# Adaptive layer norm block on one Trainium2 core: reciprocal roots of the later norms as exp(-0.5 ln x) on ScalarE instead of a square root there and a reciprocal on VectorE

## The chip, the core and the metric

One core of one Trainium2 chip runs the whole program: TensorE (PE, with its weight loads shown as PEld), VectorE (DVE), ScalarE (ACT), GpSimd (POOL) and SyncE (SP), and the DMA queues. The metric is the device time of one execution in microseconds. Before the change it is 1487.86 us, the median of three runs (1487.08, 1487.86 and 1491.67). A profiled execution took 1492.2 us, 4.3 us more than the median.

## What is computed

The input x has 8 batches of 512 tokens of 128 features, in float32. Cut to what matters here:

```python
h = layernorm(x) * (1 + ca) + sa                  # early norm, not touched
x = x + ga * linear_attention(h)                  # unit q and k, exp features, causal sums
h = layernorm(x) * (1 + cb) + sb                  # (x - m) / sqrt(var + 1e-5): "deviation"
xn = h / sqrt(mean(h * h) + 1e-5) * gamma1        # "rms_root"
attn_out = softmax_attention(xn) @ o_w + o_b + xn # 16 heads of 64, rope, causal
an = attn_out / sqrt(mean(attn_out**2) + 1e-5) * gamma2    # "t_root"
aff = softmax(an @ router_w + router_b)           # 31 experts, the best 3 are taken
x = x + gb * (gelu shared expert + 3 routed experts + an + attn_out)
```

The three roots with a name in quotes are what the change is about. Each is taken for a batch at a time, from a tile of 128 partitions by 4 numbers (one number for each of the batch's 512 tokens).

## The kernel before

The program runs in four stages, each closed by a barrier of all engines.

**Set-up and the first norm** (to about 125 us). A table of shift and scale rows is made, then a loop over the batches makes q, k and v. Its square roots (L665, L680) stay as they are.

**Linear attention** (about 125 to 500 us). `AUNITS` is 64 units of work: for a unit n, `unit_of(n)` gives the batch (8 units each, two halves of heads) and the token tile t = n % 4. In a unit TensorE multiplies k and q features, VectorE masks the product (L1534), TensorE applies it to v and to the running state, ScalarE copies the turned k features (`save_kT`, L736) and the output (`save_o`, L743) out of PSUM, and VectorE divides (`divide`, L1555 to L1557, once for each unit). Features for later halves are made on the way: VectorE takes a minimum (`clip_above`, L1522), ScalarE an exponential (`feature_exp`, L730) and GpSimd a maximum (`clip_below`, L542, L544). The second layer norm and the rms norm of batch b ride along in fixed units, set by the constants of L331 and by `norm_at(n, first)`, which is b when n = first + 8 b: statistics at unit 9 + 8 b, the roots at 10 + 8 b (`N_ROOT`), the first and second half of the norm on VectorE at 11 + 8 b and 12 + 8 b, squares with a sum on ScalarE at 13 + 8 b, and the scaling by the rms at 21 + 8 b. On ScalarE unit n = 10 + 8 b ends with `deviation(b)` (L703) and, if b is above 0, `rms_root(b - 1)` (L720); on VectorE `norm_first` and `norm_scale` begin with a reciprocal (L1576, L1591). So batches 0 to 6 have their deviation inside the loop; batch 7's, the rms roots of batches 6 and 7 and their norms stand behind the loop (L781 to L790, L1620 to L1627), in a stretch where the engines mostly follow one another. GpSimd and VectorE share the work of splitting the weights there (L562, L1626).

**Softmax attention and routing** (about 500 to 1249 us). `UNITS` is 64 units, one for each pair of heads of a batch. In each, TensorE projects, multiplies q and k, turns the probabilities (L1195) and multiplies them with v; VectorE takes row minima (L1651), rotates (L1637) and scales the context (`scale_context`, L1679, once a unit); ScalarE takes exponentials with row sums (`exp_p`, L803), copies turned probabilities out of PSUM (`save_pt`, L808) and saves projections (`save_raw`, L816). The routing of batch b rides along at units given by L364: squares with sums and the root at 13 + 8 b (`T_SQUARE`; L828 and `t_root`, L832), then `make_an` on VectorE at 14 + 8 b, which begins with a reciprocal (L1706), the turn at 15 + 8 b, logits, an exponential (`gate_exp`, L846), the choice of experts and the sending of rows. Within unit u the root comes after the last `exp_p` of the unit and before `save_pt(u, 2)` and `exp_p(u + 1, 0)`. Batches 0 to 6 are done inside the loop.

**Routing of the last batch, experts and the end** (from about 1249 us). Batch 7's squares, `t_root`, logits and choice come between two barriers while GpSimd sends the rows of batch 6 with 12 indirect DMAs (L630), then 12 more for batch 7 once VectorE has its destinations (L1763). Then come the experts, whose first use of Gelu is prepared at L905, and the output.

All waits are semaphores written by hand: `act.wait_ge(sem, n)` holds ScalarE's queue until the count is reached, `.then_inc` raises it at the end of the instruction. `link(ins, sem, at)` on VectorE raises a semaphore and waits for it, so that the next instruction reads what this one wrote. Besides the ACTIVATE instructions, ScalarE executes ACT_TABLE_LOAD instructions. The kernel's source has none; they are put in when the program is built.

Of the kernel before, what the change touches and what calls it, by code (L numbers as in the profile page):

```python
# [24 lines left out]
ACT = mybir.ActivationFunctionType  # L25
# [3 lines left out]
D = 128  # L29
NB, SEQ = 8, 512  # L30
TB = SEQ // P
# [60 lines left out]
def build_block(nc, a, out):  # L92
    ctx = ExitStack()
    with ctx:
        def sb(name, shape, dt=F32, where=ctx):
            return where.enter_context(nc.sbuf_tensor(name, shape, dt))

        def sem(name):
            return ctx.enter_context(nc.semaphore(name))
# [23 lines left out]
        t_ms = sb("t_ms", [P, TB])  # L123
# [9 lines left out]
        root2s, neg_s, wfeat, eps_col = (small[:, i:i + 1] for i in range(4))  # L133
# [61 lines left out]
        mv = sb("mv", [P, NT, 2], where=wa)  # L195
        std = sb("std", [P, NT], where=wa)
        ms = sb("ms", [P, TT], where=wa)
# [103 lines left out]
        def unit_of(n):  # L301

            s, t = divmod(n, TB)
            return s, s // HALF, s % HALF, t

        def clipped_in(n):

            s, _, _, t = unit_of(n)
            f = 2 * s + (3, 3, 4, 4)[t]
            return [(f, c) for c in ((0, 1), (2, 3))[t % 2]] if f < 2 * SETS else []  # L310
# [5 lines left out]
        def states(n):  # L316
# [8 lines left out]
        a3_dve, a3_var, a3_std, a3_ms, a3_rms, xn_ready, xnT_done, xnT_saved, ao_set = (  # L325
            sem("a3_" + n) for n in ("dve", "var", "std", "ms", "rms", "xn_ready", "xnT_done", "xnT_saved",
                                     "ao_set"))
# [3 lines left out]
        N_STATS, N_ROOT, N_FIRST, N_SECOND, N_SQUARE, N_SCALE, N_TURN, N_BIAS = 9, 10, 11, 12, 13, 21, 22, 23  # L331

        def norm_at(n, first):

            b, r = divmod(n - first, HALF * TB)
            return b if r == 0 and 0 <= b < NB and n < AUNITS else None
# [4 lines left out]
        h2_ready = sem("a3_h2_ready")  # L341
# [307 lines left out]
        def _(act):  # L649
            act.wait_ge(ld_mod, 32)  # L650
            nc.scalar.activation(c_e[:], c_t[:], ACT.Exp, scale=-1.0).then_inc(su_exp, 1)
            for n in range(2 * NB):
                b, half = divmod(n, 2)
# [42 lines left out]
            norms(NB - 1)  # L696
            save_qk(NB - 1)

            def deviation(b):
                act.wait_ge(a3_var, b + 1)  # L700
                if b:
                    act.wait_ge(h2_ready, b)
                nc.scalar.activation(std[:, 0:TB], mv[:, 0:TB, 1], ACT.Sqrt, bias=eps_col).then_inc(a3_std, 1)  # L703

            def norm_squares(b):
                act.wait_ge(h2_ready, b + 1)
# [6 lines left out]
                    m = nc.scalar.activation(slab_x[:, (b * TB + t) * P:(b * TB + t + 1) * P], ao_all[:, b * TB + t, :], ACT.Square,  # L713
                                             accum_out=ms[:, at:at + 1])
                m.then_inc(a3_ms, 1)

            def rms_root(b):
                act.wait_ge(a3_ms, b + 1)
                m = ms[:, b % 2 * TB:(b % 2 + 1) * TB]
                nc.scalar.activation(m, m, ACT.Sqrt, bias=eps_col, scale=1.0 / D).then_inc(a3_rms, 1)  # L720

            def save_xn(b, turned):
                act.wait_ge(xnT_done, b + 1)
# [2 lines left out]
            def feature_exp(f, c):  # L726
                s, is_q = divmod(f, 2)
                act.wait_ge(min_done, f * HP + c + 1)
                e = (kf, qf)[is_q][:, s % HALF, c]
                nc.scalar.activation(e, e, ACT.Exp, bias=neg_s).then_inc(exp_done, 1)  # L730
# [24 lines left out]
            for n in range(AUNITS):  # L755
                s, b, j, t = unit_of(n)
                clips = clipped_in(n)
                if t % 2 == 1:
                    for f, c in clips[:1]:
                        feature_exp(f, c)  # L760
                if turned_in(n) is not None:
                    save_att(turned_in(n))
                if n + 1 < AUNITS:
                    save_kT(n + 1)
                if norm_at(n, N_TURN) is not None:
                    save_xn(norm_at(n, N_TURN), bank[4])
                if t % 2 == 0:
                    for f, c in clips[:1]:
                        feature_exp(f, c)
                save_o(n)  # L770
                for f, c in clips[1:]:
                    feature_exp(f, c)
                if norm_at(n, N_ROOT) is not None:
                    deviation(norm_at(n, N_ROOT))
                    if norm_at(n, N_ROOT):
                        rms_root(norm_at(n, N_ROOT) - 1)
                if norm_at(n, N_SQUARE) is not None:
                    norm_squares(norm_at(n, N_SQUARE))
            act.wait_ge(ld_wqkv, 16)
# [2 lines left out]
            act.wait_ge(x1_done, NB)  # L782
            act.wait_ge(w_split, 1)
            nc.scalar.activation(w_hl[:, 0].bitcast(F32R), w_src, ACT.Copy).then_inc(w_split, 1)
            deviation(NB - 1)
            rms_root(NB - 2)
            norm_squares(NB - 1)
            rms_root(NB - 1)
            save_xn(NB - 2, bank[0])
            save_xn(NB - 1, bank[1])  # L790
            def x_high(b):
# [37 lines left out]

            def t_root(b):  # L830
                act.wait_ge(t_msd, (b + 1) * TB)
                nc.scalar.activation(t_ms[:], t_ms[:], ACT.Sqrt, bias=eps_col, scale=1.0 / D).then_inc(t_rms, 1)  # L832

            def square_in(u, t):
                b = batch_at(u, T_SQUARE)
# [94 lines left out]
            for i in range(STEPS):  # L930
# [5 lines left out]
                for t in range(tiles_in(i)):  # L936
                    m = nc.scalar.activation(hid[:, i % 2, t * P:(t + 1) * P], bank[2 + i % 2][:, t * P:(t + 1) * P], ACT.Gelu,  # L937
                                             bias=w_in[:, i % RING, t, 2 * P:WROW])
# [450 lines left out]
        def _(dve):  # L1389
            v = nc.vector  # L1390

            def link(ins, s, at):

                ins.then_inc(s, 1)
                dve.wait_ge(s, at)
# [10 lines left out]
            n = 4  # L1406
# [155 lines left out]
            in_norm = count_from(1)  # L1562
# [9 lines left out]
                m.then_inc(a3_var, 1)  # L1572

            def norm_first(b):
                dve.wait_ge(a3_std, b + 1)
                link(v.reciprocal(std[:, 0:TB], std[:, 0:TB]), a3_dve, next(in_norm))  # L1576
                for t in range(TB):
                    m = v.scalar_tensor_tensor(ao_all[:, b * TB + t, :], x_all[:, b * TB + t, :], mv[:, t, 0:1], mod_all[:, b, 4, :],
                                               ALU.subtract, ALU.mult)
                link(m, a3_dve, next(in_norm))  # L1580
# [5 lines left out]
                m.then_inc(h2_ready, 1)  # L1586

            def norm_scale(b):
                dve.wait_ge(a3_rms, b + 1)
                m4 = ms[:, b % 2 * TB:(b % 2 + 1) * TB]  # L1590
                link(v.reciprocal(m4, m4), a3_dve, next(in_norm))  # L1591
                for t in range(TB):
                    m = v.scalar_tensor_tensor(ao_all[:, b * TB + t, :], ao_all[:, b * TB + t, :], m4[:, t:t + 1], rows[:, R_G1:R_G1 + D],
                                               ALU.mult, ALU.mult)
                m.then_inc(xn_ready, 1)
# [91 lines left out]
            step = count_from(1)  # L1687
# [14 lines left out]
                link(v.tensor_scalar(filled, const[:, C_EIOTA:C_EIOTA + NE], float(ROWS), None, ALU.mult), t_dve, next(step))  # L1702

            def make_an(b, an=None):
                dve.wait_ge(t_rms, b + 1)
                link(v.reciprocal(t_ms[:], t_ms[:]), t_dve, next(step))  # L1706
                for t in range(TB):
                    m = v.scalar_tensor_tensor(t_rows[:, b % 2, t, 0:D] if an is None else an[:, t], ao_all[:, b * TB + t, :], t_ms[:, t:t + 1],
                                               rows[:, R_G2:R_G2 + D], ALU.mult, ALU.mult)
                m.then_inc(an_ready, 1)  # L1710
# [270 lines left out]
```

## Time and profile before

| | |
|---|---|
| median of three runs | 1487.86 us |
| the profiled execution | 1492.2 us |
| its span | 1490.4 us |
| TensorE busy | 1206.6 us, 81% of the span |
| VectorE busy | 1082.5 us, 73% |
| GpSimd busy | 909.2 us, 61% |
| ScalarE busy | 862.5 us, 58% |
| chain that ended last | PE 40%, DVE 21%, POOL 14%, issue 13%, ACT 7% |

The profiled execution's own time is 1.8 us more than its span; what lies outside the span is not seen in the trace. "Busy" is time in which an engine executes; the chain that ended last follows the work back from the last instruction, each step to what released it. "Granted clock" of TensorE is a share of its full speed, 1.00 being 2.4 GHz and 0.50 being 1.2 GHz.

A row of busy time by stretch gives the stretch's start and end and its length, then for PE, PEld, DVE, ACT and POOL the busy time with the number of instructions, then the granted clock, the busy share of the DMA engines and their GB/s; the row "sum" is over all stretches asked for. The stretch of unit n ends where unit n's instruction of that line begins.

### The profile page before, as it was taken

The numbers are of one execution on the slowest core, as the hardware profiler recorded it, in microseconds if no ns is written. First come the engines' busy times: TensorE is split into PE (matmuls) and PEld (weight loads), VectorE is DVE, ScalarE is ACT, GpSimd is POOL, SyncE is SP. The second block draws the span as 40 slices with busy tenths as digits, with TensorE's granted clock in tenths as the row PEclk, the third lists the DMA queues.
The fourth block names the chain that finished last, engine by engine and source line by source line (L and its number), as shares of the span: only waits on it lengthen the run. The fifth ranks groups of instructions, "written<-read, shape, count | busy, mean of one in ns | idle before, by whom it ended". The sixth has DMA issues, their size and how long they took to land.

```text
span 1490.4 us, 31287 instructions
## 1 busy us (share of the span) xinstructions
PE 1206.6 (81%) x10362; PEld 841.5 (56%) x10362; DVE 1082.5 (73%) x2986; ACT 862.5 (58%) x2115; POOL 909.2 (61%) x722
## 2 busy tenths in 40 slices
PE   4884988878887499999999999999999984478840
PEld 2343656555555266666666666666666653366740
DVE  7763777777776588887988889888888875243435
ACT  3343445554554378887787877878777783132310
POOL 0225866677772465655577585766857665477773
PEclk8675999999999599999999999999999997698985
DMA  9999970000001122322223232332233221576737
GB/s 330 409 410 408 386 97 2 2 2 2 2 4 42 31 73 68 85 75 71 72 78 82 75 90 67 89 81 74 81 81 84 72 67 46 156 234 198 212 112 232
DMA packets 143915, 178.14 MB, mean 120 GB/s; under 512 B 23569, under 2 KB 106033, under 8 KB 143633
## 3 DMA queue, kind: packets, MB, share of 16 engines
q1 hardware_dynamic: 127728, 153.37, 33.8%
q0 software_dynamic: 7104, 14.66, 2.8%
q10 hardware_dynamic: 8928, 8.16, 1.9%
q8 instruction: 84, 1.38, 0.4%
q14 instruction: 71, 0.57, 0.1%
HBM read 58.98 MB, written 87.78 MB: 98 GB/s over the span
## 4 chain that ended last, share of the span: by engine, by line
PE 40%; DVE 21%; POOL 14%; issue 13%; ACT 7%; DMA 3%; SPq 1%; DVEq 0%; POOLq 0%; ACTq 0%
PE bank L947 29%; POOL y_rows L639 6%; PE pt_banks L1195 5%; PE pt_banks L947 3%; DVE slab_q L1651 2%; DVE work L1522 2%; POOL x_rows L630 1%; DVE sq_qkn L1534 1%; POOL k_hl L582 1%; DVE q_hl L1642 1%; DVE slab_q L1637 1%; POOL x_rows L596 1%; PE bank L1016 1%; PE bank L1075 1%; ACT angles L736 1%
## 5 line engine op out<-in xcount | busy, mean ns | idle before, releaser
L576 POOL TENSOR_TENSOR slab_k<-slab_q 128x512 f32<-128x512 f32 x128 | 210.8, 1666 | 198.5 <-DVE slab_q L1637 198.4
L1651 DVE CUSTOM_DVE_ANT_0 slab_q<-bank,const 128x128 f32<-128x128 f32 (+2 forms) x384 | 181.5, 509 | 86.9 <-PE bank L947 84.6
L808 ACT ACTIVATE slab_v<-pt_banks 128x256 f32<-128x256 f32 (+3 forms) x256 | 180.1, 703 | 109.0 <-PE pt_banks L1195 104.3
L803 ACT ACTIVATE slab_q<-slab_q,low 128x128 f32<-128x128 f32 (+2 forms) x384 | 219.1, 574 | 10.1 <-DVE low L1651 9.8
L1637 DVE TENSOR_TENSOR slab_q<-slab_k,rope 128x1024 f32<-128x1024 f32 x128 | 161.3, 1261 | 3.6 <-DMA slab_k<-slab_k 3.4
L542 POOL TENSOR_SCALAR work<-work,small 128x512 f32<-128x512 f32 x64 | 129.4, 2022 | 52.0 <-ACT work L730 49.2
L947 PE MATMUL bank<-slab_v,mod_store 128*64 128x512 f32 (+3 forms) x1024 | 152.0, 439 | 9.8 <-issue 9.8
L947 PE MATMUL bank<-k_hl,q_hl 64*128 64x256 f32 (+2 forms) x1152 | 153.3, 371 | 7.9 <-POOL k_hl L582 6.7
L1195 PE MATMUL pt_banks<-const,slab_q 128*128 128x128 f32 x1024 | 152.0, 281 | 4.7 <-ACT slab_v L808 4.7
L639 POOL DMA_INDIRECT y_rows<-slab_v,slab_q x126 | 122.6, 973 | 52.1 <-issue 37.5
L1195 PEld LDWEIGHTS pt_banks<-const,slab_q 128*128 128x128 f32 x1024 | 110.8, 141 | 43.4 <-issue 23.8
L947 PEld LDWEIGHTS bank<-slab_v,mod_store 128*64 128x64 f32 x1024 | 69.7, 136 | 93.2 <-issue 82.2
L544 POOL TENSOR_SCALAR kf<-kf 128x512 f32<-128x512 f32 x64 | 95.2, 1488 | 43.2 <-ACT kf L730 39.8
L947 PEld LDWEIGHTS bank<-k_hl,q_hl 64*128 64x128 f32 x1152 | 89.8, 188 | 47.1 <-issue 33.8
L947 PE MATMUL bank<-x_hl,w_hl 128*128 128x512 f32 x384 | 107.8, 416 | 6.0 <-POOL x_hl L569 3.6
L816 ACT ACTIVATE slab_k<-bank,cols 128x512 f32<-128x512 f32 x128 | 87.3, 682 | 40.6 <-DVE slab_q L1637 36.0
L582 POOL TENSOR_TENSOR q_hl<-slab_k,q_hl 128x512 fp32r<-128x512 f32 x64 | 90.3, 1410 | 24.8 <-DVE q_hl L1642 24.8
L937 ACT ACTIVATE slab_k<-bank,w_in 128x128 f32<-128x128 f32 x126 | 36.1, 368 | 119.0 <-PE bank L947 119.0
L1534 DVE TENSOR_TENSOR sq_qkn<-pt_banks,const 128x512 f32<-128x512 f32 x128 | 81.8, 680 | 14.7 <-PE pt_banks L947 14.5
L596 POOL DMA_INDIRECT x_rows<-t_rows,dest x72 | 78.3, 1088 | 21.9 <-issue 16.5
L947 PE MATMUL pt_banks<-work,kf 64*128 64x128 f32 x1024 | 81.2, 302 | 8.3 <-POOL work L542 7.7
L582 POOL TENSOR_TENSOR k_hl<-slab_k,k_hl 128x512 fp32r<-128x512 f32 x64 | 82.6, 1291 | 0.0
(300 smaller groups left out, 2658.1 us busy)
## 6 DMA issues: line engine op xcount, KB each, us to landing
x_rows<-slab_x SPq DMA_DIRECT2D x5, 13000.0 KB, 80.5
slab_k<-slab_k SPq DMA_DIRECT2D x512, 64.0 KB, 2.1
mod_store<-inv_rows SPq DMA_DIRECT2D x128, 128.0 KB
w_in<-w_rows SPq DMA_DIRECT2D x64, 128.5 KB
slab_q<-x_rows SPq DMA_DIRECT2D x126, 65.0 KB
w_in<-w_rows ACTq DMA_DIRECT2D x62, 128.5 KB
w_rows<-in_w SPq DMA_DIRECT2D x2, 2048.0 KB, 53.0
picks<-y_rows SPq DMA_DIRECT2D x4, 768.0 KB, 4.7
```

Source lines behind the costliest of these rows:

```text
L542: nc.gpsimd.tensor_scalar(qf[:, s % HALF, c], qf[:, s % HALF, c], EXP_LOW, wfeat, ALU.max, ALU.mult).then_inc(qw_ready, 1)
L544: nc.gpsimd.tensor_scalar(kf[:, s % HALF, c], kf[:, s % HALF, c], EXP_LOW, None, ALU.max).then_inc(kf_ready, 1)
L576: nc.gpsimd.tensor_tensor((q_rot, k_rot)[which][:, u % 2, :], part[:, 2 * which, :], part[:, 2 * which + 1, :], ALU.add).then_inc((q_ready ...
L582: nc.gpsimd.tensor_tensor(hl[:, 1].bitcast(F32R), (q_rot, k_rot)[which][:, u % 2, :], hl[:, 0], ALU.subtract).then_inc(qk_lo, 1)
L639: nc.gpsimd.indirect_dma_start(y_rows, bass.IndirectOffsetOnAxis(slot_id[:, r, t:t + 1].bitcast(U32), 0), y_sb[:, r, t, :], None).then_inc ...
L803: nc.scalar.activation(pr, pr, ACT.Exp, bias=low[:, t, h:h + 1], scale=-1.0, accum_out=rsum[:, u % 2, t, h:h + 1]).then_inc(p_exp, 1)
L808: nc.scalar.activation(pt[:, :, 0:t + 1, t * P:(t + 1) * P], pt_banks[:, :, 0:(t + 1) * P].rearrange("p h (k q) -> p h k q", q=P), ACT.Cop ...
L947: return nc.tensor.matmul(o, l, r, start=start, stop=stop, **kw)
L1195: m = nc.tensor.transpose(bank[5 + h][:, k * P:(k + 1) * P], prob[t][:, h, k * P:(k + 1) * P], ident)
L1534: v.tensor_tensor(att_w[:, n % 2, par], bank[5 + par][:].rearrange("p (c q) -> p c q", q=P), mask_a.unsqueeze(1).to_broadcast([P, HP, P]), ...
L1637: v.tensor_tensor(part[:, k, :], raw[:, k, :], rope[:], ALU.mult).then_inc((q_part, k_part)[which], 1)
L1651: v.tensor_tensor_reduce(out=prob[t][:, h, :], in0=bank[3 + h][:, score_cols(t)], in1=mask_b[:, SEQ - n:SEQ], scale=1.0, scalar=3e38, op0= ...
```

## The change

The functions `deviation` and `rms_root` become one, `roots`. For each root the square root and VectorE's reciprocal are replaced by a logarithm and an exponential of minus half of it, both on ScalarE, the second waiting for the first. Where two roots are taken together the two logarithms come first, then the two exponentials. Semaphore counts double where two instructions raise them. The early norms and the other reciprocals are left alone.

```diff
-            def deviation(b):
-                act.wait_ge(a3_var, b + 1)
-                if b:
-                    act.wait_ge(h2_ready, b)
-                nc.scalar.activation(std[:, 0:TB], mv[:, 0:TB, 1], ACT.Sqrt, bias=eps_col).then_inc(a3_std, 1)
+            def roots(dev, rms):
+                if dev is not None:
+                    act.wait_ge(a3_var, dev + 1)
+                    if dev:
+                        act.wait_ge(h2_ready, dev)
+                    nc.scalar.activation(std[:, 0:TB], mv[:, 0:TB, 1], ACT.Ln, bias=eps_col).then_inc(a3_std, 1)
+                if rms is not None:
+                    act.wait_ge(a3_ms, rms + 1)
+                    m = ms[:, rms % 2 * TB:(rms % 2 + 1) * TB]
+                    nc.scalar.activation(m, m, ACT.Ln, bias=eps_col, scale=1.0 / D).then_inc(a3_rms, 1)
+                if dev is not None:
+                    act.wait_ge(a3_std, 2 * dev + 1)
+                    nc.scalar.activation(std[:, 0:TB], std[:, 0:TB], ACT.Exp, scale=-0.5).then_inc(a3_std, 1)
+                if rms is not None:
+                    act.wait_ge(a3_rms, 2 * rms + 1)
+                    nc.scalar.activation(m, m, ACT.Exp, scale=-0.5).then_inc(a3_rms, 1)
...
-            def rms_root(b):
-                act.wait_ge(a3_ms, b + 1)
-                m = ms[:, b % 2 * TB:(b % 2 + 1) * TB]
-                nc.scalar.activation(m, m, ACT.Sqrt, bias=eps_col, scale=1.0 / D).then_inc(a3_rms, 1)
...
-                    deviation(norm_at(n, N_ROOT))
-                    if norm_at(n, N_ROOT):
-                        rms_root(norm_at(n, N_ROOT) - 1)
+                    roots(norm_at(n, N_ROOT), norm_at(n, N_ROOT) - 1 if norm_at(n, N_ROOT) else None)
...
-            deviation(NB - 1)
-            rms_root(NB - 2)
+            roots(NB - 1, NB - 2)
             norm_squares(NB - 1)
-            rms_root(NB - 1)
+            roots(None, NB - 1)
...
             def t_root(b):
                 act.wait_ge(t_msd, (b + 1) * TB)
-                nc.scalar.activation(t_ms[:], t_ms[:], ACT.Sqrt, bias=eps_col, scale=1.0 / D).then_inc(t_rms, 1)
+                nc.scalar.activation(t_ms[:], t_ms[:], ACT.Ln, bias=eps_col, scale=1.0 / D).then_inc(t_rms, 1)
+                act.wait_ge(t_rms, 2 * b + 1)
+                nc.scalar.activation(t_ms[:], t_ms[:], ACT.Exp, scale=-0.5).then_inc(t_rms, 1)
...
             def norm_first(b):
-                dve.wait_ge(a3_std, b + 1)
-                link(v.reciprocal(std[:, 0:TB], std[:, 0:TB]), a3_dve, next(in_norm))
+                dve.wait_ge(a3_std, 2 * b + 2)
...
             def norm_scale(b):
-                dve.wait_ge(a3_rms, b + 1)
+                dve.wait_ge(a3_rms, 2 * b + 2)
                 m4 = ms[:, b % 2 * TB:(b % 2 + 1) * TB]
-                link(v.reciprocal(m4, m4), a3_dve, next(in_norm))
...
             def make_an(b, an=None):
-                dve.wait_ge(t_rms, b + 1)
-                link(v.reciprocal(t_ms[:], t_ms[:]), t_dve, next(step))
+                dve.wait_ge(t_rms, 2 * b + 2)
```

## Rows read from the trace of the kernel before

**Rows 1.** Groups of ScalarE's instructions: table loads, `busy us, mean ns | idle before`.

```profile
L803 ACT ACT_TABLE_LOAD x8 | 10.3, 1283 | 0.1
L832 ACT ACT_TABLE_LOAD x8 | 10.3, 1283 | 0.1
...
L730 ACT ACT_TABLE_LOAD x7 | 9.0, 1283 | 5.3 <-DVE kf L1522 5.2
L703 ACT ACT_TABLE_LOAD x7 | 9.0, 1283 | 0.1
...
L846 ACT ACT_TABLE_LOAD x1 | 1.3, 1283 | 0.0
```

**Rows 2.** ScalarE's timeline around a routing root, unit 29: start us, us.

```profile
845.64 0.19 ACT L803 ACTIVATION_READ_ACCUMULATOR slab_q<-slab_q,low 128x1 f32 x1
845.85 1.28 ACT L832 ACT_TABLE_LOAD   x1
847.14 0.30 ACT L832 ACTIVATE t_ms<-t_ms,small 128x4 f32<-128x4 f32 x1
847.35 0.79 ACT L808 ACTIVATE slab_v<-pt_banks 128x768 f32<-128x768 f32 x1
848.16 1.28 ACT L803 ACT_TABLE_LOAD   x1
```

**Rows 3.** Busy time by stretch, `divide` to `divide`: units 11, 19, ..., 51.

```profile
417.33:422.53 5.20, 3.26 (x56) 2.34 (x54) 3.22 (x7) 4.80 (x8) 3.39 (x4) 0.97 0.02 3
sum 31.32, PE 22.73 PEld 16.20 DVE 19.53 ACT 28.80 POOL 20.64; mean PE 3.79 PEld 2.70 DVE 3.26 ACT 4.80 POOL 3.44
```

**Rows 4.** The same: units 15, 23, ..., 55 (same tile, no root).

```profile
224.19:227.89 3.70, 3.20 (x56) 2.27 (x56) 3.22 (x8) 2.72 (x5) 3.35 (x4) 1.00 0.00 0
...
sum 22.52, PE 19.50 PEld 13.96 DVE 19.36 ACT 15.74 POOL 21.04; mean PE 3.25 PEld 2.33 DVE 3.23 ACT 2.62 POOL 3.51
```

**Rows 5.** The same: units 12, 20, ..., 52, behind those of rows 3.

```profile
380.11:385.63 5.52, 4.40 (x67) 2.83 (x64) 4.74 (x14) 2.31 (x4) 2.43 (x2) 1.00 0.00 0
422.53:429.05 6.52, 6.16 (x72) 3.81 (x70) 4.74 (x14) 1.79 (x4) 2.70 (x2) 0.76 0.00 1
sum 36.74, PE 33.14 PEld 20.55 DVE 28.42 ACT 11.79 POOL 15.57; mean PE 5.52 PEld 3.43 DVE 4.74 ACT 1.97 POOL 2.60
```

**Rows 6.** Chain that ended last, around the roots of unit 26.

```profile
287.71 1.28 ACT L703
...
289.51 1.28 ACT L730
...
290.80 0.72 ACT kf L730
```

**Rows 7.** Busy time by stretch, `scale_context` to `scale_context`: units 13, 21, ..., 53.

```profile
662.37:674.78 12.41, 10.56 (x79) 7.45 (x77) 9.24 (x26) 11.34 (x28) 5.29 (x5) 1.00 0.32 81
...
sum 76.02, PE 65.87 PEld 46.39 DVE 59.91 ACT 68.60 POOL 42.10; mean PE 10.98 PEld 7.73 DVE 9.98 ACT 11.43 POOL 7.02
```

**Rows 8.** The same: units 30, 35 (no root) and 61 (the last).

```profile
856.44:867.35 10.91, 10.70 (x79) 7.26 (x77) 9.95 (x33) 8.40 (x23) 9.12 (x8) 1.00 0.33 92
...
912.93:924.13 11.20, 10.80 (x78) 7.18 (x77) 10.18 (x36) 8.39 (x23) 6.25 (x5) 1.00 0.26 67
...
1207.65:1219.80 12.15, 8.98 (x73) 6.32 (x72) 10.13 (x30) 10.30 (x26) 6.97 (x7) 1.00 0.18 46
```

**Rows 9.** Timelines of GpSimd and VectorE behind the attention loop.

```profile
484.49 4.49 POOL L562 TENSOR_TENSOR w_hl<-slab_v,w_hl 128x2048 fp32r<-128x2048 f32 x1 [11.22 <-ACT w_hl L784]
...
484.84 5.07 DVE L1578 SCALAR_TENSOR_TENSOR ao_all<-x_all,mv,mod_store 128x128 f32<-128x128 f32 x4
...
493.40 0.17 DVE L1591 RECIPROCAL ms<-ms 128x4 f32<-128x4 f32 x1
```

**Rows 10.** Timeline of GpSimd, going from batch 6 to batch 7.

```profile
1264.22 0.96 POOL L630 DMA_INDIRECT x_rows<-rows_end,dest  x1 [0.30 <-issue]
1265.93 0.96 POOL L630 DMA_INDIRECT x_rows<-rows_end,dest_end  x1 [0.75 <-DVE dest_end L1763]
```

## The prediction

> **What bounds the kernel now.** I read the groups of ScalarE's instructions first. Thirty-one of its table loads stand in the stages behind the first norm: 8, 8, 7 and 7 at four lines and one at L846; each takes 1283 ns [rows 1]. They come in pairs: one so that the square root can run, one so that the exponentials can go on [rows 2]. The question is which of them hold up the end, as ScalarE is busy for only 58% of the span. So I cut both attention stages at an instruction that comes once a unit and compared units with a root to units without.
>
> In linear attention the six stretches that hold a root with both loads take 31.32 us together [rows 3]; the six at the same tile position without one take 22.52 us [rows 4]. VectorE works the same in both (19.53 and 19.36 us), so it is not its work that makes the difference; ScalarE is busy for 28.80 of the 31.32 us. The chain that ended last goes through both loads [rows 6]. The stretch behind shows something else: of six, four are like the one of 6.52 us at a granted clock of 0.76, and two like the one of 5.52 us at 1.00 [rows 5]. The fall comes after TensorE was busy for only 3.26 of 5.20 us, behind ScalarE's loads [rows 3]; in the root-free stretches TensorE is busy for 3.20 of 3.70 us and the clock is 1.00 [rows 4].
>
> In softmax attention TensorE is the bound: it is busy for 10.80 of the 11.20 us of a root-free unit [rows 8]. In the six units with a root it is busy for 65.87 of 76.02 us while ScalarE fills 68.60 [rows 7]: for that moment ScalarE is the bound.
>
> **The change, part by part.**
>
> Table loads. If one table set holds logarithm and exponential, ScalarE goes into the linear attention with one load (one of the 7 at L730 stays), and the other 30 go: 6 at L730, 7 at L703, 8 at L832, 8 at L803 and the one at L846 [rows 1]. That is 30 times 1.283 us, 38.5 us of ScalarE's time. Only what lies on the path counts.
>
> Added instructions. Nothing shows a logarithm. The nearest rows are the square root of the same 128x4 tile, 0.30 us [rows 2], which I take for both new ones; nothing excludes a logarithm as dear as the 0.72 us of a 128x512 exponential [rows 6], and none below the 0.19 us of the shortest row [rows 2]. Of neighbours 0.2 us is seen at the pitch (847.14 to 847.35). A pair of roots goes from two instructions to four, 0.4 us and some 0.1 us for the wait on ScalarE's own result; a single root from one to two, 0.3 us. Behind the waiting exponential stands all of ScalarE's queue: feature exponentials, or `save_pt(u, 2)`. So the loads' 2.57 us become 2.1 to 2.3 us of net relief. Both new self-waits are for an instruction just issued, so nothing else can hold them. The wait for `a3_ms` now stands ahead of the deviation's exponential, but that sum was made five units earlier.
>
> Linear attention, units 11 to 51. Excess over the root-free stretch: 31.32 - 22.52 = 8.8 us. The relief of 2.1 us is more than the 1.5 us of excess per unit, so I take all of it. Bounds: 5 us, if the added instructions at their dearest take their part back, and 8.8.
>
> The clock. If TensorE no longer stands still there, the stretch behind should run like the two at 5.52 us: 36.74 - 6 x 5.52 = 3.6 us [rows 5]; bounds 0 and 3.6. The seventh root, unit 58, has only one load, as no feature exponential comes behind it (7 loads at L730, one of them at the start) [rows 1]; I count 0, with 1.3 us as its upper bound.
>
> Softmax attention. A root-free unit leaves TensorE 0.4 us idle [rows 8]. With that, the six root units would take 65.87 + 6 x 0.4 = 68.3 us, 7.7 us less; the last root's, unit 61, I give the same 1.3 us (bounds 0 and 2.2, the relief): 9.0. Something is paid back: the unit behind a root's is 10.91 us now against 11.20 [rows 8], as it starts with other engines ahead. That is 0.3 each, some 1.5 us. Net 7.5 us. Bounds: 12.3 (all of TensorE's idle 10.15 and 2.2 for the last), and 4. What is late next there is TensorE itself.
>
> Reciprocals. Twenty-four of 0.17 us leave VectorE [rows 9]. In the loops TensorE or the chain across engines sets the pace: 0.
>
> Behind the attention loop no load stands in the path (the square root's set is there already). VectorE's four operations of L1578 take 5.07 us, beside a GpSimd operation of 4.49 us that began before them, and most of that is waiting for it: 0.3 us more for the first root is covered by it. The second has VectorE at L1591 only at 493.40 [rows 9]. I take 0; without that cover it would be 0.3 us twice.
>
> The last batch's root loses a load that VectorE waited for, 1.28 us. But GpSimd is still sending batch 6's rows, one every 1.27 us, until 1264.22 + 0.96 = 1265.2 us, and goes on to batch 7 at 1265.93 [rows 10]. Its sends set the end there: 0. Without that cover it would be 1.3 us, again more gain.
>
> Sum: 8.8 + 3.6 + 7.5 = 19.9 us. On the profiled execution that is 1492.2 - 19.9 = 1472.3 us; I set it against the median, 4.3 us lower: 1487.9 - 19.9 = 1468.0 us.
>
> One rule against the trace: the load row is followed by its user 0.01 us later, and the row before it ends 0.02 us ahead of it, so a switch is 1.28 us here [rows 2]. The Trainium skill, "ScalarE: Activation LUTs", section "What ACT_TABLE_LOAD costs", adds a drain of about 1380 ns to every switch, 2.66 us in all; no such gap is in these rows. By that figure 30 loads would be 80 us of ScalarE's time, yet the sum would not move, as it goes by the stretches' excess.
>
> **Rivals.**
>
> *Logarithm and exponential are in different sets as built, slower.* The trace tells only that the square root and the exponential are not taken from one set; of the logarithm it tells nothing. Then every root still has two loads, now both ahead of its exponential. In linear attention each of six roots costs some 0.45 us more (2.8 us), the seventh has a second load and 0.5 us, of which I take half: 0.9. Behind the loop there would be four loads where there is none: the first two hidden beside GpSimd's 4.49 us [rows 9], the second two on the path, 2.57 + 0.3 less the reciprocal's 0.2: 2.7. Softmax attention: 7 x 0.3 = 2.1. The last root: 1.28 + 0.3 - 0.2 = 1.4, now on the path, since VectorE's destinations are what GpSimd's next send is put down to [rows 10]. Sum 9.9 us: 1498 us. It decides from the first load that is there between a logarithm and its exponential. For it: nothing in the source asks for a set, and the exponential had one of its own before. Against it: nothing in the trace either. I give it 0.27.
> By the Trainium skill, "ScalarE: Activation LUTs", section "Table sets: the hidden batching unit", a logarithm followed by an exponential is one load, from a set that has both; "ScalarE activation tables: per-element evaluation and per-set limits", section "Table sets in the compiler and the runtime", says that loads are placed by the greedy longest run. That speaks for my forecast. The first page's section "Same chain, other wiring" also tells of a logarithm made of two table sets and two full instructions, which speaks for this rival. No row here shows either.
>
> *Loads gone, but little comes of it.* The clock stays where it is (0 for 3.6), and in softmax attention the relief is given back in the next units (3 for 7.5): 8.8 + 3 = 11.8 us, 1476 us. For it: unit 30's 10.91 us against 11.20 shows that such payback exists. Against it: the root-free stretches hold 1.00 [rows 4]. Chance 0.16.
>
> *Nothing comes of it*: another wait ends last wherever the loads did, 1486 us. The chain [rows 6] speaks against it. Chance 0.06.
>
> **How the numbers follow.** 0.51 for the forecast, 1468, whose own range by the bounds is 1462 (8.8 + 3.6 + 1.3 + 12.3 = 26.0 us) to 1479 (5 + 0 + 4 = 9 us). About 0.3%, 4.5 us, is what a measurement of this kernel can tell from no change. Faster: 0.51 + 0.16 = 0.67; within: 0.06; slower: 0.27. As the slower rival has more than 2 in 10, the range has to reach into it, to just above its 1498; the forecast's last microsecond is cut: 1463 to 1499.
>
> **What would show it.** Right: no load at L832, L703's place or L803, one at L730 (by its new line), in all 30 fewer; stretches of units 11 to 51 at about 3.8 us with the clock at 1.00, those behind at 5.5; routing-root units at about 11.4. GpSimd's first send of batch 7 still near 16 us behind its first of batch 6. Wrong: any load between a logarithm and its exponential, which is the slower rival at once; or loads gone with the root units still at 12.7, which would mean that the squares, not the loads, hold TensorE up; or a clock below 0.8 behind the roots as before, which takes 4 us off the gain.

## The result: 0.6% slower, by the rival and not by the forecast

The changed kernel takes 1498.61 us (median of 20 runs, 1494.18 to 1507.12), the kernel before, run 20 times beside it, 1490.27 us (1480.69 to 1498.77). The ratio is 1.0064 with a 95% interval of 1.0044 to 1.0085. Here and below the ratio is not simply the quotient of the two medians, which is 1.0056 here. The forecast was 1468.0 us, faster; the time is that of the rival with two table sets, 1498 us. The profiled execution of the changed kernel took 1502.67 us, 4 us above its median, so its stages show somewhat more loss than a usual run has.

The first thing to look at is the groups of ScalarE's instructions in the profile of the changed kernel: table loads with their lines, then the instructions themselves (busy us, mean ns | idle before).

```profile
L704 ACT ACT_TABLE_LOAD x8 | 10.3, 1283 | 0.1
L711 ACT ACT_TABLE_LOAD x8 | 10.3, 1283 | 0.1
L835 ACT ACT_TABLE_LOAD x8 | 10.3, 1283 | 0.1
L837 ACT ACT_TABLE_LOAD x8 | 10.3, 1283 | 0.1
...
L704 ACT ACTIVATE std<-mv,small 128x4 f32<-128x4 f32 x8 | 2.4, 298 | 0.1
...
L711 ACT ACTIVATE std<-std 128x4 f32<-128x4 f32 x8 | 1.6, 206 | 0.1
...
L736 ACT ACT_TABLE_LOAD x1 | 1.3, 1283 | 5.3 <-DVE kf L1527 5.3
L708 ACT ACT_TABLE_LOAD x1 | 1.3, 1283 | 0.0
L714 ACT ACT_TABLE_LOAD x1 | 1.3, 1283 | 0.0
```

L704 is the logarithm and L711 the exponential of the deviation, L835 and L837 those of the routing root. Where two roots are taken together, L708 and L714 follow L704 and L711 without a load of their own; standing alone behind the loop they have one each. So every logarithm, or pair of logarithms, has a load, and every exponential or pair of exponentials behind it has one too. What was 31 loads [rows 1] is now 35. Of those at the feature exponentials only the first is left (L736) and of those at `exp_p` none, since each root now ends in a set that serves the exponential. A logarithm takes 298 ns and the exponential behind it 206 ns; the square root took 0.30 us [rows 2].

The timeline of ScalarE and TensorE around the same kind of place as [rows 2], here unit 45 of the changed kernel (start us, us, engine line op; in square brackets the engine's idle time before, in us, and what ended it):

```profile
1033.84 1.28 ACT L835 ACT_TABLE_LOAD   x1
...
1035.13 0.30 ACT L835 ACTIVATE t_ms<-t_ms,small 128x4 f32<-128x4 f32 x1
...
1035.45 1.28 ACT L837 ACT_TABLE_LOAD   x1
1035.53 0.27 PE L1208 MATMUL bank<-const,rinv 128*8 128x128 f32 x1
...
1036.74 0.21 ACT L837 ACTIVATE t_ms<-t_ms 128x4 f32<-128x4 f32 x1
1036.85 0.79 ACT L811 ACTIVATE slab_v<-pt_banks 128x768 f32<-128x768 f32 x1
...
1037.70 1.97 PE L1200 MATMUL pt_banks<-const,slab_q 128*128 128x128 f32 x8 [1.90 <-ACT slab_v L811]
...
1039.32 1.63 PE L952 MATMUL bank<-w_hl,x_hl 128*128 128x512 f32 x3
```

In [rows 2] the copy that TensorE waits for (`save_pt`, L808, now L811) stood between the two loads; now it stands behind both. TensorE is held for 1.90 us. Its next eight transposes then take 1.97 us; in the kernel before the same eight take 1.09:

```profile
1030.28 1.09 PE L1195 MATMUL pt_banks<-const,slab_q 128*128 128x128 f32 x8 [0.39 <-ACT slab_v L808]
1031.13 0.94 PE L947 MATMUL bank<-w_hl,x_hl 128*128 128x512 f32 x3
```

Busy time by stretch (length; PE, PEld, DVE, ACT, POOL; granted clock) tells why: the stand-still, the 3.3 us behind it, the rest of the unit.

```profile
1035.80:1037.70 1.90, 0.00 (x1) 0.01 (x1) 1.90 (x3) 1.89 (x4) 0.99 (x1) 1.00 0.01 2
1037.70:1041.00 3.30, 3.30 (x13) 2.55 (x13) 0.19 (x2) 2.58 (x7) 2.55 (x2) 0.50 0.30 90
1041.00:1046.22 5.22, 5.22 (x40) 3.32 (x41) 3.62 (x10) 3.45 (x11) 2.79 (x3) 0.99 0.38 94
```

Behind the stand-still the granted clock is 0.50, the lower level of 1.2 GHz, for some 3 us. The root units of softmax attention as a whole (units 45 and 53, and the sum of 13, 21, ..., 53), to be held against [rows 7]:

```profile
1031.71:1046.22 14.51, 12.54 (x82) 8.80 (x81) 9.70 (x31) 11.77 (x29) 6.62 (x6) 0.88 0.28 74
1124.39:1137.34 12.95, 10.98 (x81) 7.58 (x81) 9.70 (x31) 11.54 (x29) 6.63 (x6) 1.00 0.26 68
sum 85.08, PE 73.06 PEld 49.31 DVE 56.84 ACT 69.91 POOL 40.42; mean PE 12.18 PEld 8.22 DVE 9.47 ACT 11.65 POOL 6.74
```

Unit 53 shows what a root unit costs when the clock does not fall: 12.95 us, 0.23 more than the 12.72 before. Five of these six fell to 0.88 and took 14.17 to 14.51 us. The first of the six, unit 13, is shorter in both kernels: it went from 12.41 to 14.17 us. TensorE's timeline in unit 53 has the same stand-still, and the transposes behind it at the upper level:

```profile
1130.38 1.09 PE L1200 MATMUL pt_banks<-const,slab_q 128*128 128x128 f32 x8 [1.90 <-ACT slab_v L811]
```

The two executions by stage, cut at the same instructions (first and last `divide`, first and last `scale_context`):

| us | before | changed |
|---|---|---|
| to the first `divide` | 155.7 | 156.7 |
| linear attention | 321.7 | 319.0 |
| between the stages | 59.2 | 60.7 |
| softmax attention | 704.0 | 714.5 |
| from there to the end of the span | 249.9 | 249.6 |

Softmax attention lost 10.6 us, the stretch between the stages 1.5, and linear attention gained 2.7. The seven root units of softmax attention went from 88.2 to 99.0 us together, and its last unit from 10.4 to 12.1, at a clock of 0.72; the units right behind a root became 1.5 us shorter in sum. So 1.7 us of the 10.6 are not in a root unit at all: the clock of the last unit fell in this execution and in that of `one_load` below, and in none of the others, and why is not shown.

Two of these differences are small beside what single executions show of themselves. The stretch to the first `divide`, in which all kernels here do the same work, took between 149.2 and 157.7 us in the ten profiled executions. The stretch between the stages took 60.3 us in `routing_only`, where nothing in it was changed, so of its 1.5 us only some 0.4 is more than that.

### The profile page after: what moved, and what is told of

It is laid out like the page before. It is cut to its first block, busy times and chain, and to the rows that moved or that the text cites. A ratio compares the mean times of both kernels' runs of the same rounds, so it can differ in the third digit from the quotient of the medians.

```text
span 1500.6 us, 31291 instructions
## 1 busy us (share of the span) xinstructions
PE 1217.4 (81%) x10362; PEld 848.3 (57%) x10362; DVE 1070.6 (71%) x2962; ACT 871.2 (58%) x2143; POOL 909.0 (61%) x722
## 4 chain that ended last, share of the span: by engine, by line
PE 40%; DVE 21%; POOL 14%; issue 14%; ACT 8%; DMA 2%; SPq 1%; DVEq 0%; POOLq 0%; ACTq 0%
PE bank L952 30%; POOL y_rows L639 7%; PE pt_banks L1200 5%; PE pt_banks L952 2%; DVE work L1527 2%; DVE slab_q L1654 1%; POOL k_hl L582 1%; DVE q_hl L1645 1%; POOL x_rows L596 1%; DVE sq_qkn L1539 1%; ACT angles L742 1%; DVE slab_q L1640 1%; PE bank L1080 1%; PE bank L1021 1%; POOL slab_k L576 1%
## 5 line engine op out<-in xcount | busy, mean ns | idle before, releaser
L811 ACT ACTIVATE slab_v<-pt_banks 128x256 f32<-128x256 f32 (+3 forms) x256 | 180.2, 704 | 116.3 <-PE pt_banks L1200 110.2
L952 PE MATMUL bank<-slab_v,mod_store 128*64 128x512 f32 (+3 forms) x1024 | 155.5, 446 | 1.3 <-issue 1.3
L1539 DVE TENSOR_TENSOR sq_qkn<-pt_banks,const 128x512 f32<-128x512 f32 x128 | 81.9, 681 | 14.5 <-PE pt_banks L952 14.2
```

Source lines behind the costliest of these rows:

```text
L811: nc.scalar.activation(pt[:, :, 0:t + 1, t * P:(t + 1) * P], pt_banks[:, :, 0:(t + 1) * P].rearrange("p h (k q) -> p h k q", q=P), ACT.Cop ...
L952: return nc.tensor.matmul(o, l, r, start=start, stop=stop, **kw)
L1539: v.tensor_tensor(att_w[:, n % 2, par], bank[5 + par][:].rearrange("p (c q) -> p c q", q=P), mask_a.unsqueeze(1).to_broadcast([P, HP, P]), ...
```

## The experiments

**Theories.** A: the loads between logarithm and exponential make it slower, and loads were on the path before too, so that without them the forecast would hold. B: the added instructions and self-waits (ScalarE's waits for its own logarithm) cost the time. A1 and C: what counts of the loads is where they stand: two ahead of the copy hold TensorE 1.9 us, and most of the loss is the clock that falls behind that stand-still. B1, B2 and D are their rivals, named with the runs.

**1. One explicit load of a set that has both.**

```diff
+            nc.scalar.preload_act_table_set("natural_log_exp_and_others")
             act.wait_ge(su_dve, SU_STEPS)
             act.wait_ge(su_sin, 3)
```

> The changed kernel with one explicit table load of the set that holds both logarithm and exponential, ahead of the first feature exponential. Theory A (the loads between logarithm and exponential are what made it slower, and the loads were on the path before too): behind this one load no table load is left until Gelu's, 34 fewer than in the changed kernel; the root units of linear attention (11, 19, ..., 51) take about 3.8 us, those behind them 5.5 at a clock of 1.00, the root units of softmax attention about 11.4; the whole is some 20 us below the kernel before, ratio 0.984 to 0.989. Rival B (the added instructions and the waits on ScalarE's own results cost the time, the loads are hidden): the loads go, but the time stays at or above that of the kernel before, ratio 1.00 to 1.006.

1468.34 us (median of 6; 1464.12 to 1475.15), ratio 0.9873, 0.9843 to 0.9903. The groups of ScalarE's instructions show three loads in set-up, this one and Gelu's, and nothing else:

```profile
L755 ACT ACT_TABLE_LOAD x1 | 1.3, 1283 | 0.0
L911 ACT ACT_TABLE_LOAD x1 | 1.3, 1283 | 0.1
```

Busy time by stretch, as in [rows 3], [rows 5] and [rows 7] (sums of units 11 to 51, of 12 to 52, then units 21 and the sum of 13 to 53 of softmax attention):

```profile
sum 25.67, PE 22.65 PEld 16.20 DVE 19.55 ACT 15.21 POOL 20.67; mean PE 3.77 PEld 2.70 DVE 3.26 ACT 2.53 POOL 3.44
...
sum 32.96, PE 27.06 PEld 17.31 DVE 28.07 ACT 13.44 POOL 15.22; mean PE 4.51 PEld 2.89 DVE 4.68 ACT 2.24 POOL 2.54
...
739.60:750.91 11.31, 11.04 (x82) 7.61 (x81) 10.28 (x31) 8.97 (x27) 6.24 (x5) 1.00 0.29 76
...
sum 66.96, PE 65.41 PEld 45.31 DVE 60.14 ACT 53.81 POOL 37.37; mean PE 10.90 PEld 7.55 DVE 10.02 ACT 8.97 POOL 6.23
```

Theory A holds and B falls: with the same logarithms, exponentials and self-waits the kernel is 21.5 us below the kernel before by the medians (1489.82 us for the latter beside it) and 19 us by the ratio, and 28 to 30 us below the changed one. The forecast was right that the loads are on the path and right on the size of the whole gain, though not on its parts, as told below; its assumption that the kernel as built would have one load for both functions was wrong. One expectation did not hold: units 11 and 19 took 5.30 us, not 3.8, in this execution:

```profile
202.31:207.62 5.31, 4.81 (x60) 3.46 (x58) 3.32 (x8) 2.38 (x5) 3.58 (x4) 0.71 1.22 156
...
285.38:289.14 3.76, 3.26 (x58) 2.33 (x56) 3.23 (x7) 2.57 (x7) 3.37 (x4) 1.00 0.02 4
...
294.65:300.42 5.77, 5.77 (x85) 4.55 (x82) 4.38 (x13) 1.90 (x4) 5.31 (x4) 0.75 0.01 3
```

There is no load in the first of these, and yet its clock is 0.71; the third is unit 29, two behind the root's unit 27, at 0.75 and 0.5 us over the 5.23 of such units at 1.00. In linear attention the clock still falls in five of the first six batches, only in other units. That sheds light on the kernel before as well. In two of its six batches the clock fell in the root's own stretch, units 19 and 43:

```profile
244.76:250.03 5.27, 4.76 (x58) 3.32 (x56) 3.32 (x8) 4.87 (x8) 3.46 (x4) 0.68 0.02 5
...
374.79:380.11 5.32, 4.82 (x61) 3.53 (x60) 3.32 (x8) 4.91 (x8) 3.51 (x4) 0.71 0.01 3
```

There it cost some 0.1 us against 5.20, as ScalarE's loads held the unit up anyway, and the stretches behind were the two of 5.51 and 5.52 us [rows 5]. With the loads gone the same fall shows in full: 5.30 us against 3.76.

**2. The copy put back between the loads.** The exponential of `t_root` moves behind `save_pt(u, 2)`; loads and instructions stay the same in number.

```diff
                 if u:
                     save_pt(u - 1, 2)
+                if batch_at(u - 1, T_SQUARE) is not None:
+                    t_root_exp(batch_at(u - 1, T_SQUARE))
                 exp_p(u, 0)
```

> The changed kernel with the routing root's exponential moved behind save_pt(u, 2), so that only one load and the logarithm stand ahead of that copy, as in the kernel before. Loads and instructions are the same in number. Theory A1 (TensorE waits for the copy behind both loads, for 1.9 us instead of 0.4, and its clock falls): the root units of softmax attention go from 14.5 us back to 12.7 to 13.0 at a clock of 1.00, the whole stage from 714.5 to about 704 us, the total to that of the kernel before, ratio 0.998 to 1.001. Rival B1 (the time is ScalarE's sum, in whatever order): the root units stay at 14.5 us, ratio 1.006.

1491.9 us (12 runs), ratio 1.0024, 0.9999 to 1.0049: not told from the kernel before. Six root units are at 12.50 to 12.82 us with the clock at 1.00, softmax attention takes 704.6 us. The seventh is the exception, although the wait for the copy is short there too:

```profile
1020.45:1033.26 12.81, 11.05 (x81) 7.78 (x81) 10.13 (x33) 11.54 (x29) 7.45 (x7) 1.00 0.31 81
...
1201.82:1216.22 14.40, 11.79 (x72) 7.32 (x72) 9.48 (x32) 10.40 (x27) 8.75 (x8) 0.76 0.16 42
```

ScalarE is as busy in the first (11.54 us) as in the changed kernel's units (11.54 to 11.77), so rival B1, its sum whatever the order, falls. For six of seven units theory A1 is borne out. In the seventh, unit 61, TensorE stands still twice, first for VectorE's `rinv`, then 0.38 us for the copy. It does so in the kernel before as well (first line below, at a clock of 1.00 throughout [rows 8]), and here the clock fell to 0.50 behind the second:

```profile
1211.47 0.27 PE L1203 MATMUL bank<-const,rinv 128*8 128x128 f32 x1 [1.45 <-DVE rinv L1659]
```

```profile
1205.63 0.27 PE L1213 MATMUL bank<-const,rinv 128*8 128x128 f32 x1 [1.46 <-DVE rinv L1667]
```

So the same waits can end either way, and a wait of 1.9 us for one copy is not the only thing behind which the clock falls.

**3 and 4. One root at a time.** `early_two_only` puts square root and reciprocal back in `t_root` and `make_an`; `routing_only` is the kernel before with the change in these two alone.

> The changed kernel with the routing root (t_root) put back to square root and reciprocal; the deviation and the rms root of linear attention stay changed. Theory A1: softmax attention is back at 704 us, linear attention 2 to 3 us shorter than before as in the changed kernel, the stretch between the stages 1.5 us longer: ratio 0.998 to 1.001. Rival B2 (the four loads behind the attention loop make the difference): ratio 1.004 to 1.006.

> The kernel before with the routing root alone changed. Theory A1: the root units of softmax attention are at 14.5 us with the clock at 0.88, the whole some 10 us above the kernel before: ratio 1.006 to 1.009, that is the whole slowdown. Rival B2: ratio 1.000 to 1.002.

`early_two_only`: 1492.38 us (12 runs), ratio 1.0002, 0.9973 to 1.0031; linear attention 319.1 us, softmax attention 703.5, between them 61.7. `routing_only`: 1499.53 us (10 runs), ratio 1.0061, 1.0037 to 1.0086; 326.5, 709.7 and 60.3. The routing root alone gives the changed kernel's ratio, so rival B2 falls. In the profiled execution softmax attention is only 5.7 us longer than before, against 10.6 in the changed kernel, as the clock fell in fewer units. All root units at 0.88, as I had expected, is thus a miss. The root units, from the stretches of one execution, are of two kinds with nothing between:

```profile
849.14:862.11 12.97, 11.00 (x82) 7.58 (x81) 9.71 (x33) 11.54 (x29) 6.67 (x6) 1.00 0.27 71
940.22:954.74 14.52, 12.55 (x81) 8.80 (x81) 9.70 (x31) 11.75 (x29) 6.62 (x6) 0.88 0.28 73
```

Three of the first six are like the first at 1.00; three are at 0.88 and 14.17 to 14.52 us, and the last root's is at 0.88 and 13.81 us. The linear attention of this execution is 4.8 us longer than before although nothing in it was changed; 2.9 us of it are one unit 12 of 9.24 us, so single executions of that stage are good for some 5 us and no better.

**5. TensorE kept busy.**

```diff
                 pe.wait_ge(v_ready, min(u + TB, UNITS))
+                if batch_at(u, T_SQUARE) is not None:
+                    for _ in range(3):
+                        mm(bank[2][:, P:4 * P], ident, mask_b[:, 0:3 * P])
```

> The changed kernel with three matmuls without a reader (128x384, into columns of bank 2 that are written anew afterwards) put ahead of the turn of the inverses, in the seven units with a routing root, where TensorE otherwise stands still for 1.9 us. ScalarE's instructions are unchanged. Theory C (of the 1.8 us that a root unit lost, 0.25 is ScalarE's and 1.5 the granted clock, which falls behind TensorE's stand-still): the clock of units 13, 21, ..., 53 stays at 1.00 in all, they take 12.9 to 13.1 us, the softmax stage is 7 to 9 us shorter than the changed kernel's 714.5; ratio to the kernel before about 1.000 to 1.002. Rival D (the clock's fall is a symptom, the path through ScalarE costs it all): the units stay at 14.2 to 14.5 us, ratio 1.006 or more, as the added matmuls are extra work.

1493.36 us (12 runs), ratio 1.0021, 0.9997 to 1.0046, against the changed kernel's 1.0064. TensorE's timeline and the stretch of unit 45:

```profile
1020.64 2.20 PE L952 MATMUL bank<-const 128*128 128x384 f32 x6
1022.68 0.27 PE L1211 MATMUL bank<-const,rinv 128*8 128x128 f32 x1
1022.82 1.09 PE L1200 MATMUL pt_banks<-const,slab_q 128*128 128x128 f32 x8
```

```profile
1016.83:1029.79 12.96, 12.89 (x88) 8.64 (x87) 9.80 (x33) 11.54 (x29) 5.62 (x6) 1.00 0.21 57
```

ScalarE does the same as in the changed kernel, and TensorE has 2.2 us more to do per unit; yet the transposes take 1.09 us again, all seven root units run at 1.00 (12.65 to 13.07 us), and softmax attention takes 704.5 us in place of 714.5. Theory C holds: of what a root unit lost where the clock fell, some 1.5 us is the clock and 0.2 to 0.3 is ScalarE's. Rival D falls.

**6 and 7. Loads put back one by one** into the kernel with the shared set, ahead of the routing logarithm (`one_load`) and also between it and the exponential (`two_loads`). They load the set that is there already.

```diff
                 act.wait_ge(t_msd, (b + 1) * TB)
+                if b < NB - 1:
+                    nc.scalar.preload_act_table_set("natural_log_exp_and_others")
```

> The kernel with the shared set, with one table load (of the set that is there already) put back ahead of each of the seven routing logarithms in the loop. Theory A (loads are priced by where they stand, whatever they load): the root units go from 11.3 to about 12.0 us (between 11.5 and 12.6, part of the load is covered), clock 1.00, the whole about 5 us above the kernel with the shared set. Rival (a load costs only by switching to another set, or is covered): they stay at 11.3.

> The same with a second load between the logarithm and the exponential, which is the changed kernel's order of instructions at these seven places. Theory A with C: root units at 12.95 us where the clock holds and at 14.5 us where it falls, as in the changed kernel, the whole 10 to 20 us above the kernel with the shared set. Rival: below 12.6 us.

`one_load`: 1472.52 us (4 runs), ratio 0.987, 0.9827 to 0.9914. `two_loads`: 1482.85 us (10 runs), ratio 0.9959, 0.993 to 0.9988.

```profile
1013.72:1025.40 11.68, 10.99 (x82) 7.58 (x81) 9.91 (x31) 10.26 (x28) 6.62 (x6) 1.00 0.31 80
```

```profile
829.04:842.01 12.97, 11.00 (x82) 7.59 (x81) 9.79 (x31) 11.54 (x29) 6.65 (x6) 1.00 0.27 70
920.51:935.04 14.53, 12.56 (x82) 8.81 (x81) 9.70 (x31) 11.75 (x29) 6.65 (x6) 0.88 0.28 73
```

From 11.30 us with none, the first load adds 0.38 us (the rest of its 1.28 is covered; in batch 0, whose unit is shorter, it adds 1.1), the second 1.29, all of it, and on top comes 1.5 us where the clock falls. A reload of the set that is there costs what a switch costs: 1283 ns each, and 12.97 us for a root unit against 12.95 in the changed kernel. Of `one_load`'s seven units two miss the expected 11.5 to 12.6 us by a little: the first at 11.38 us, and the last root's at 12.63 with the clock at 0.86. One of `two_loads`' units, unit 45, took 12.35 us, but the unit before it took 11.26 in place of 10.65, so that the two together, 23.61 us, are of the kind at 1.00 (10.65 + 12.97). For `one_load` the interval is too wide to see the whole 5 us; its stage is 6.5 us longer than with the shared set alone (697.8 against 691.4): 2.8 us in the root units of the first six batches, 2.0 in the last root's and 1.8 in the last unit, the latter two at clocks of 0.86 and 0.72.

**8. The reciprocals back**, as exp(+0.5 ln x) and VectorE's reciprocal, with the shared set.

> The kernel with the shared set, with all exponentials of plus a half of the logarithm and VectorE's 24 reciprocals back: it tells what their removal is worth. Theory E (the reciprocal of norm_scale is on the path in units 14 + 8 b): those units go back from 5.53 to 5.83 us, those of softmax attention behind a root from 10.71 to 10.9, 2 to 4 us in all, ratio 0.989 to 0.990. Rival (it is covered, and the 0.3 us had another cause): no difference, ratio 0.987.

1466.25 us (4 runs), ratio 0.9836, 0.9793 to 0.988. The stretches are as theory E has them: units 22, 30, ..., 54 of linear attention at 5.83 us against 5.53 or 5.54, those behind a root in softmax attention at 10.90 to 11.00 against 10.71. But the whole is not slower: the expected ratio of 0.989 to 0.990 lies outside the interval. What the removed reciprocals give is some 3 us by the stretches of one execution and is not seen in the time, so nothing more is claimed for it.

## Why the prediction was wrong, and where it was right

**The step that failed** is the first under "Table loads": "If one table set holds logarithm and exponential, ScalarE goes into the linear attention with one load". A set with both exists, as experiment 1 shows, but in the kernel as built one load never serves both: there is one ahead of each logarithm or pair of them and another ahead of the exponential behind, 35 in place of 1. I had given this 0.27, against 0.51 for the forecast. The condition was an *if* that the trace of before could not decide, and the chance leaned on the statement of the Trainium skill, "ScalarE: Activation LUTs", section "Table sets: the hidden batching unit", that a logarithm and an exponential behind it are one load. The trace does not agree with that for the kernel as built: behind the first norm it has 35 loads up to Gelu's. It agrees once the shared set is asked for: 1 load. The other rule that I counted for the forecast, loads placed by the greedy longest run ("ScalarE activation tables: per-element evaluation and per-set limits", section "Table sets in the compiler and the runtime"), isn't borne out either, although the page gives it for each block and where blocks end is not seen: even within one root, where the exponential is ScalarE's next instruction behind the logarithm, a load was placed between the two. The two-set, two-instruction logarithm that I set against it is not what happened: each logarithm is one ACTIVATE of 298 ns.

**The forecast's sum, tested by experiment 1**, point by point:

- Total: forecast 1468.0 us, measured 1468.34; 19.9 us less expected, 21.5 less by the medians and 19 by the ratio. That the times agree to 0.3 us is luck: the kernel before came out 2 us higher here than in the three runs that I started from, and the terms below are off in both directions.
- Linear attention, units 11 to 51: 8.8 us expected; 31.32 - 25.67 = 5.7 us. Four units are at 3.76 us, as expected, two at 5.30 because the clock fell there. The stage as a whole gave 12.0 us against the 12.4 of this term and the next, but 3.3 us of it came from the units 14, 22, ..., 62 that I had at nothing: 39.8 to 36.5 us, half by the reciprocal and half by the clock of unit 14.
- The clock, units 12 to 52: 3.6 us expected; 36.74 - 32.96 = 3.8 us. But the fall was moved and not removed: 1.5 us each in units 11 and 19, and 0.9 us in the units 13 behind. The term was right in its place and too large for the stage. I had misread the two stretches of 5.52 us as ones where the clock held: it had fallen one unit earlier, behind the loads (0.68 and 0.71, experiment 1).
- Softmax attention: 7.5 us expected. The six root units gave 76.02 - 66.96 = 9.1 us and the last 1.5 us; the payback of 0.3 us per batch didn't come, the units behind became 0.2 us shorter instead, as `make_an` lost its reciprocal (experiment 8). The stage as a whole: 704.0 to 691.4 us, 12.6 us.
- Reciprocals: 0 expected. By stretches they are worth some 3 us; I took them as covered in the loops.
- Logarithm: 0.30 us taken, 0.298 measured; the exponential behind it 0.206.

**The rival's sum, tested by the changed kernel.** Total 9.9 us expected, 1498 us; measured 8.3 us between the medians, 1498.61 us. But it is right by cancellation:

- Linear attention: 3.7 us more expected (6 x 0.45 is 2.7 and not 2.8, so 3.6 by its own terms). The root units 11 to 51 became longer by 32.31 - 31.32 = 1.0 us in sum. The unit with the seventh root's second load stayed at 4.01 us, where I had 0.9. And the units 22, 30, ..., 62, which hold the norm's scaling, and unit 14 went from 39.8 to 36.5 us together, half of it by the reciprocal and half because the clock did not fall in unit 14 this time. The stage became 2.7 us shorter.
- Behind the loop: 2.7 us expected. The first pair of loads is covered by GpSimd's split of the weights, as said; of the second, VectorE waits 2.29 us for the exponential, and the end of this stretch is 0.9 to 1.5 us later, of which 1.1 is also there in `routing_only`, where nothing in it was changed.
- Softmax attention: 2.1 us expected, 10.6 measured. This is the term that was mis-sized. "7 x 0.3" priced the added instructions and took the loads as the same two loads. Where the clock holds, that is right: 12.95 against 12.72 us. What was missed is that the copy for TensorE changed places with a load, from between them to behind both, which made one stand-still of 0.39 us into one of 1.90, and that the clock fell behind it (experiments 2 and 5). Another 1.7 us is the last unit's, at a clock of 0.72, with no cause shown.
- The tail: 1.4 us expected. GpSimd's first send of batch 7 waits 1.80 us in place of 0.75 [rows 10]: 1.05 us. The whole of the time behind the last `scale_context` did not grow with it (249.9 and 249.6 us).

In the sentence on what would show it I had named "any load between a logarithm and its exponential, which is the slower rival at once"; that is what the first view of the changed kernel showed.

## What to carry to other kernels

- Two functions being in one table set helps only if that set is the one loaded. Count the table loads in the program as built; if they come in pairs around a logarithm and an exponential, load the shared set by name once, ahead of both: here that single instruction turned 1.0064 into 0.9873.
- Price a load by what stands behind it on its queue. Of two loads of 1.28 us ahead of a copy that TensorE waits for, the first cost 0.38 us and the second all of itself; moving the copy between them took the 10 us of the stage back without removing anything.
- Where an engine's delay makes TensorE stand still, reckon with what the clock may take behind it: here 1.5 us, in many units and not in all, on top of the 1.3 us of the second load. An estimate from busy times at a clock of 1.00 leaves this out.
- A fall of the clock can hide behind another engine's wait and show once that wait is gone: 0.1 us against 1.5 in linear attention.

## What was not expected of the hardware

After a stand-still of 1.9 us TensorE's granted clock was 0.50 for some 3 us in unit 45, and the mean shows the same fall in most root units, but not in all: the same instructions with the same stand-still gave 12.95 us in one unit and 14.5 in others, within one execution, and nothing between. In the kernel before, with a stand-still of 0.39 us there, none of the seven fell; with three matmuls without a reader in the gap none fell either. But unit 61 of `copy_between` fell with the waits of the kernel before, 1.46 and 0.38 us, and the last unit fell in two of the ten executions. What decides between the two kinds isn't settled by these runs. Nor is it in linear attention, where the clock fell in some batches of every kernel run here, mostly in the first, second or third unit behind a root, with loads or without.
